# Fused attention and FFN loop on one core: the down and up projections, their operands' rounding and their PSUM banks placed elsewhere, the rescaling of the hidden values on GpSimd

### What does this kernel compute?

```python
h = h + attn(layernorm(h), ...)
h = h + ffn(layernorm(h), ...)

def attn(x, Wq, bq, Wk, bk, Wv, bv, Wout, bout):   # T=64 images attend to each other, B=196 tokens
    q = (x @ Wq.T + bq) * 16 ** -0.5               # 12 heads of 16
    k = x @ Wk.T + bk
    v = x @ Wv.T + bv
    ...
    probs = softmax(einsum('bqd,bkd->bqk', q, k))
    return einsum('bqk,bkd->bqd', probs, v) @ Wout.T + bout   # heads put together again

def ffn(x0, w1, b1, alpha_w1, alpha_a1, w2, b2, alpha_w2, alpha_a2):   # 192 -> 768 -> 192
    quant = lambda x, a: round(clip(x / a, -8, 7))
    x1 = quant(x0, alpha_a1.mean()) @ quant(w1, alpha_w1[:, None]).T
    x1 = gelu(x1 * alpha_w1 * alpha_a1.mean() + b1)          # exact gelu
    hq = quant(clip(x1, -10, 10), alpha_a2.mean())
    x2 = hq @ quant(w2, alpha_w2[:, None]).T
    return x2 * alpha_w2 * alpha_a2.mean() + b2
```

### Which lines change?

In `phase_c`, on each engine:

- PSUM: up's three pairs of matmuls write to banks 6, 1 and 2 instead of 1, 2 and 1; down writes to bank 7 instead of 5.
- TensorE: the xt transposes go from near the head of half-step i = 1 (ahead of the q projection) to behind the transposes of the probabilities; down goes from behind up to ahead of the xt transposes; the first up pair goes behind the v projection. Waits are adapted to the new banks.
- ScalarE: the two rescaling activations over the hidden values are gone; the copy of xq_t goes behind those of p_t.
- GpSimd: a new multiply and add over 128 x 1536 values does the rescaling, and it and the rounding to hq are in half-step i = 0 of the couple's next pass instead of i = 1; the last sum, h_new, comes over from VectorE.
- VectorE: clips go from i = 1 to i = 0, with limits for values not yet rescaled; the FFN layernorm's statistics go behind y; the rounding of the FFN's input (f_y, xq) goes from the end of i = 0 to the middle of i = 1; the scaling of down's result (o) goes ahead of the v sums, and the division of the attention sums (inv, a) goes to the end of each half-step.

Cut here: the declaration of semaphores and the arithmetic that prepares the clip limits.

```diff
 q_p, k_p = bank[1][:, 0:HG * 128], bank[2][:, 0:HG * 128]
-up_p = [bank[1], bank[2], bank[1]]
+up_p = [bank[6], bank[1], bank[2]]
 pt_p = [bank[4][:, 0:3 * 128], bank[5][:, 0:3 * 128]]
-down_p = bank[5][:, 0:2 * D].rearrange("p (c d) -> p c d", c=2)
+down_p = bank[7][:, 0:2 * D].rearrange("p (c d) -> p c d", c=2)
...
-                    if i == 0 and j == 1 and d[5]:
+                    if i == 0 and j == 2 and d[4]:
+                        pe.wait_ge(gelu_ready, (d[4][0] - 1) * HJ + 2)
+                    if i == 0 and j == 3 and d[5]:
...
                     last = pe.transpose(at_p[:, k, :], a[:, k * KP:(k + 1) * KP], ident[:])
                 last.then_inc(at_done, 1)
-            if i == 1 and d[3]:
-                n, p = d[3]
-                pe.wait_ge(xq_ready, n)
-                if s1:
-                    pe.wait_ge(yt_copied, s1[0])
-                if s3:
-                    pe.wait_ge(a_ready, s3[0] - 1)
-                for c in range(2):
-                    for k in range(KT):
-                        last = pe.transpose(xt_p[:, k, c * 128:(c + 1) * 128], xq[:, c, k * KP:(k + 1) * KP],
-                                            ident_h[:])
-                last.then_inc(xt_done, 1)
             if s1:
                 pe.wait_ge(yt_copied, s1[0])
                 if i == 0 and d[4]:
...
-                    pe.wait_ge(gelu_ready, d[4][0] * HJ)
+                    pe.wait_ge(gelu_ready, (d[4][0] - 1) * HJ + 4)
                 project_qk(*s1, w_q, q_p, q_done)
             if s4:
...
             if s1:
+                if i == 0 and d[4]:
+                    pe.wait_ge(gelu_ready, d[4][0] * HJ)
                 project_qk(*s1, w_k, k_p, k_done)
...
                 reuse(pe, a_ready, n, 4)
-                if i == 1 and d[3]:
-                    pe.wait_ge(xt_copied, d[3][0])
                 for k in range(KT):
                     last = pe.transpose(yt_p[:, k, :], y[:, k * KP:(k + 1) * KP], ident[:])
                 last.then_inc(yt_done, 1)
...
                     pe.wait_ge(diff_ready, s2[0])
-                elif i == 0 and d[5]:
-                    pe.wait_ge(o_ready, d[5][0])
                 for half in range(2):
...
                                             ident[:])
                     last.then_inc(pt_done, 1)
+            if i == 1 and d[4]:
+                n, p = d[4]
+                pe.wait_ge(hq_ready, n)
+                if s2:
+                    pe.wait_ge(diff_ready, s2[0])
+                else:
+                    reuse(pe, o_ready, n, 1)
+                for c in range(2):
+                    for j in range(HJ):
+                        last = pe.matmul(down_p[:, c, :], hq[:, p, j, c * 128:(c + 1) * 128], q2[:, j, :],
+                                         start=(j == 0), stop=(j == HJ - 1))
+                last.then_inc(down_done, 1)
             if i == 1 and d[3]:
-                pe.wait_ge(xt_copied, d[3][0])
-                if isinstance(d[3][0], int) and d[3][0] == 1:
-                    pe.wait_ge(weights_ready, 2)
-                if s1:
-                    pe.wait_ge(q_ready, s1[0])
-                elif d[4]:
-                    pe.wait_ge(gelu_ready, d[4][0] * HJ)
-                up(0)
+                n, p = d[3]
+                pe.wait_ge(xq_ready, n)
+                if s0:
+                    pe.wait_ge(yt_copied, s0[0])
+                for c in range(2):
+                    for k in range(KT):
+                        last = pe.transpose(xt_p[:, k, c * 128:(c + 1) * 128], xq[:, c, k * KP:(k + 1) * KP],
+                                            ident_h[:])
+                last.then_inc(xt_done, 1)
             if s1:
                 reuse(pe, v_ready, s1[0], 1)
...
             if i == 1 and d[3]:
+                n, p = d[3]
+                pe.wait_ge(xt_copied, n)
+                if isinstance(n, int) and n == 1:
+                    pe.wait_ge(weights_ready, 2)
+                if s2:
+                    pe.wait_ge(diff_ready, s2[0])
+                else:
+                    pe.wait_ge(gelu_ready, (n - 1) * HJ)
+                up(0)
                 if s1:
-                    pe.wait_ge(k_ready, s1[0])
+                    pe.wait_ge(q_ready, s1[0])
                 up(1)
             if s3:
                 n, p = s3
                 pe.wait_ge(pt_copied, n * 2)
-            if i == 1 and d[4]:
-                n, p = d[4]
-                pe.wait_ge(hq_ready, n)
-                for c in range(2):
-                    for j in range(HJ):
-                        last = pe.matmul(down_p[:, c, :], hq[:, p, j, c * 128:(c + 1) * 128], q2[:, j, :],
-                                         start=(j == 0), stop=(j == HJ - 1))
-                last.then_inc(down_done, 1)
-            if s3:
-                n, p = s3
                 reuse(pe, a_ready, n, 1)
                 if s0:
                     pe.wait_ge(yt_copied, s0[0])
...
             if i == 1 and d[3]:
-                pe.wait_ge(gelu_ready, (d[3][0] - 1) * HJ + 2)
+                if s1:
+                    pe.wait_ge(k_ready, s1[0])
                 up(2)
...
 @block.scalar
 def _(act):
-    def rescale(n, p, half):
-        G = g[:, p, 3 * half:3 * half + 3, :]
-        act.wait_ge(gelu_ready, (n - 1) * HJ + 3 * half + 3)
-        nc.scalar.activation(G, G, ACT.Identity, bias=levels[:, 2:3], scale=means[:, 3:4]).then_inc(scaled, 1)
     def body(*d):
         for i in range(2):
             s0, s1, s2, s3, s4 = tiles(d, i)
...
                 nc.scalar.copy(a_t[:], at_p).then_inc(at_copied, 1)
-            if i == 0 and d[4]:
-                rescale(*d[4], 0)
-            if i == 1 and d[3]:
-                n, p = d[3]
-                act.wait_ge(xt_done, n)
-                reuse(act, up_done, n * 3, 3)
-                nc.scalar.copy(xq_t[:], xt_p).then_inc(xt_copied, 1)
             if s1:
...
                 last.then_inc(q_ready, 1)
-            if i == 0 and d[4]:
-                rescale(*d[4], 1)
             if s2:
...
                 n, p = d[3]
+                act.wait_ge(xt_done, n)
+                reuse(act, up_done, n * 3, 3)
+                nc.scalar.copy(xq_t[:], xt_p).then_inc(xt_copied, 1)
                 if isinstance(n, int) and n == 1:
                     act.wait_ge(f_prepped, 1)
...
                 tt(h_b[:], h_res[:, p], b_out[:], ALU.add).then_inc(hb_ready, 1)
-            if i == 1 and d[3]:
+            if i == 0 and d[4]:
+                pool.wait_ge(clipped, d[4][0] * 2)
+                reuse(pool, down_done, d[4][0])
+            if i == 0 and d[3]:
                 n, p = d[3]
                 reuse(pool, hn_ready, n)
                 tt(f_hb[:, p, 0], h_mid[:, p, 0], b2[:], ALU.add)
-            if i == 1 and d[4]:
-                pool.wait_ge(clipped, d[4][0] * 2)
-                reuse(pool, down_done, d[4][0])
-            if i == 1 and d[3]:
+            if i == 0 and d[4]:
+                n, p = d[4]
+                q_steps.begin(pool)
+                q_steps.link(pool, ts(g[:, p], g[:, p], means[:, 3:4], ROUND, ALU.mult, ALU.add))
+                ts(hq[:, p], g[:, p], 1.0, -ROUND, ALU.mult, ALU.add).then_inc(hq_ready, 1)
+            if i == 0 and d[3]:
                 n, p = d[3]
                 tt(f_hb[:, p, 1], h_mid[:, p, 1], b2[:], ALU.add).then_inc(f_hb_ready, 1)
             if i == 1 and d[4]:
                 n, p = d[4]
-                ts(hq[:, p], g[:, p], 1.0, -ROUND, ALU.mult, ALU.add).then_inc(hq_ready, 1)
+                pool.wait_ge(o_ready, n)
+                pool.wait_ge(f_hb_ready, n)
+                if not (isinstance(n, int) and n <= 2):
+                    pool.wait_ge(stored[p], landed(n - 2, p, 4))
+                tt(h_new[:, p], o[:], f_hb[:, p], ALU.add).then_inc(hn_ready, 1)
     pipeline(pool, COUPLES, 6, body)
...
         G = g[:, p, 3 * half:3 * half + 3, :]
-        dve.wait_ge(scaled, (n - 1) * 2 + half + 1)
+        dve.wait_ge(gelu_ready, (n - 1) * HJ + 3 * half + 3)
         ts(G, G, levels[:, 0:1], levels[:, 1:2], ALU.min, ALU.max).then_inc(clipped, 1)
...
                 nc.vector.bn_aggr(mv[:, p, :], stats[:]).then_inc(mv_ready, 1)
-            if i == 0 and d[3]:
-                n, p = d[3]
-                f_front.begin(dve)
-                for c in range(2):
-                    last = nc.vector.bn_stats(f_stats[:, c, :], h_mid[:, p, c, :])
-                f_front.link(dve, last)
-                for c in range(2):
-                    last = nc.vector.bn_aggr(f_mv[:, p, c, :], f_stats[:, c, :])
-                last.then_inc(f_mv_ready, 1)
             if s2:
...
                     prepare_ffn()
+            if i == 0 and d[3]:
+                n, p = d[3]
+                f_front.begin(dve)
+                dve.wait_ge(mid_ready, n * 2)
+                for c in range(2):
+                    last = nc.vector.bn_stats(f_stats[:, c, :], h_mid[:, p, c, :])
+                f_front.link(dve, last)
+                for c in range(2):
```

(67 more changed lines are left out.)

### What did one profiled run look like?

The page is one execution under the profiler, slowest core; times in us unless marked ns, Lnnn a source line. Parts: engine busy times, 40 slices in busy tenths (PEclk is TensorE's granted clock), DMA queues, the critical chain, the costliest instruction groups (busy, mean ns, idle before and its releaser), DMA issues. The chain is left out here.

```text
span 3797.6 us, 85002 instructions
## 1 busy us (share of the span) xinstructions
PE 3344.7 (88%) x28408; PEld 2829.5 (75%) x28408; DVE 2506.4 (66%) x7207; ACT 1487.4 (39%) x3633; POOL 1589.2 (42%) x3853
## 2 busy tenths in 40 slices
PE   4999999999999999967999997788888888888886
PEld 3888888888888888755666665678778778777775
DVE  4787888888887666656777776555555555555554
ACT  2333333334333334312222222355455454455454
POOL 3555555555555555514555554322222222222222
PEclk8999999999999999978999999787887787878786
DMA  3111111111111111000111112000000000000000
GB/s 81 37 39 38 38 38 38 38 34 34 36 38 39 37 37 38 22 27 21 33 32 31 31 31 63 16 21 21 21 21 21 21 20 20 22 21 21 21 21 17
DMA packets 242041, 117.26 MB, mean 31 GB/s; under 512 B 139380, under 2 KB 240244, under 8 KB 241876
## 3 DMA queue, kind: packets, MB, share of 16 engines
q1 hardware_dynamic: 241972, 116.37, 12.5%
HBM read 80.82 MB, written 29.04 MB: 29 GB/s over the span
## 5 line engine op out<-in xcount | busy, mean ns | idle before, releaser
L475 PE MATMUL bank<-a_xf_t,a_w_gu 96*128 96x256 f32 x1568 | 378.8, 385 | 7.2 <-ACT a_xf_t L758 0.7
L1953 POOL TENSOR_TENSOR c_r<-c_mv,c_eps 128x1 f32<-128x1 f32 x98 | 18.7, 190 | 768.9 <-DVE c_mv L2037 768.9
L475 PEld LDWEIGHTS bank<-a_xf_t,a_w_gu 96*128 96x128 f32 x1568 | 284.3, 191 | 51.2 <-DVE a_gated L953 18.7
L1276 PE MATMUL bank<-b_w,b_y_t 96*128 96x384 f32 x784 | 290.7, 493 | 1.5 <-ACT b_y_t L1336 1.5
L1317 ACT ACTIVATE b_gelu<-b_z 128x384 f32<-128x384 f32 x196 | 102.4, 523 | 451.7 <-DVE b_z L1443 451.7
L1715 PE MATMUL bank<-c_y_t,c_w_q 96*128 96x128 f32 x1176 | 260.0, 406 | 0.5 <-ACT c_y_t L1899 0.5
L2091 DVE RECIPROCAL c_inv<-bank 128x12 f32<-128x12 f32 x98 | 22.8, 233 | 356.2 <-PE bank L1844 356.2
L1715 PEld LDWEIGHTS bank<-c_y_t,c_w_q 96*128 96x128 f32 x1176 | 243.7, 312 | 1.4 <-ACT c_y_t L1899 0.9
L529 PE MATMUL bank<-a_w_tok,a_pixels 128*128 128x192 f32 x1176 | 205.3, 332 | 34.8 <-DVE keep L939 33.6
L529 PEld LDWEIGHTS bank<-a_w_tok,a_pixels 128*128 128x128 f32 x1176 | 194.2, 194 | 39.8 <-DVE keep L939 33.6
L999 DVE TENSOR_TENSOR a_scores<-bank,a_mask 128x384 f32<-128x384 f32 x392 | 190.6, 548 | 41.6 <-PE bank L487 41.4
(11 more groups left out here) (314 smaller groups left out, 8574.6 us busy)
## 6 DMA issues: line engine op xcount, KB each, us to landing
residual<-a_h_new SPq DMA_DIRECT2D x49, 192.0 KB, 2.1
b_h_in<-residual SPq DMA_DIRECT2D x98, 96.0 KB, 1.9
residual<-b_h_new SPq DMA_DIRECT2D x98, 96.0 KB, 1.7
c_h_in<-residual SPq DMA_DIRECT2D x196, 48.0 KB, 2.1
c_h_res<-residual SPq DMA_DIRECT2D x196, 48.0 KB, 2.1
out<-c_h_new SPq DMA_DIRECT2D x196, 48.0 KB, 1.9
a_pixels<-pixels SPq DMA_DIRECT2D x14, 588.0 KB, 4.6
a_at_query<-a_line SPq DMA_DIRECT2D x98, 64.0 KB, 1.9
```

What stands on the lines that cost most here:

```text
L475: last = pe.matmul(gu_p[j % 2][:, part * N2:(part + 1) * N2], w_gu[:, k, part, j * 128:(j + 1) * 128], xf_t[:, k, :], start=(k == 0), stop ...
L1276: last = pe.matmul(up_p[half], y_t[:, p, k, :], w1[:, k, half * HALF:(half + 1) * HALF], start=(k == 0), stop=(k == KT - 1))
```

### What were the times without the change?

| What | Value |
|---|---|
| Median of three runs | 3795.52 us |
| Profiled execution, its own time | 3799.46 us |
| Span of that execution | 3797.6 us |
| TensorE (PE) busy over the span | 3344.7 us, 88% |
| VectorE (DVE) | 2506.4 us, 66% |
| ScalarE (ACT) | 1487.4 us, 39% |
| GpSimd (POOL) | 1589.2 us, 42% |
| Mean granted TensorE clock over the span | 0.904 of full speed |

### What was expected?

TensorE was taken to bound the loop, at a broken pace of 28.6 us per couple. Half of 9.2 us (3.8 idle, 5.4 half clock), written as 4.4 us, over 49 couples gave 215 us: 3580 us, range 3460 to 3720 us.

### Faster or slower?

The edit saved 5.5% of the run time.

The changed kernel takes 3590.91 us (median of four runs, 3588.12 to 3593.39) against 3799.02 us for the kernel before: a ratio of 0.9452, 95% interval 0.9434 to 0.947, or 208 us less. The forecast was 3580 us, in a range from 3460 to 3720 us.

What follows compares the result with a forecast made beforehand.

Steps and rivals of the forecast that it cites:

- this mechanism: In the touched loop: TensorE idles in waits for hq, xq and o, with half clock behind such pauses; change aims at all three.
- giving it no term: Rescaling: ScalarE loses 2.06 us per couple, GpSimd gains a pass estimated at 1.47 us; neither enters the sum per couple.
- all 3.8 us of idle per couple: TensorE's idle time, read as three waits per couple: 1.3 us hq, 0.95 us xq, 0.9 us o, each with some latency.
- half of 9.2 us per couple: Share of TensorE's idle and half-clock time taken as gain, written as 4.4 us, over 49 couples 215 us.
- 5.4 us of half clock: TensorE work in half-clock stretches behind pauses: (1 - 0.81) x 28.6 us per couple less at full clock.
- The half: Only half of 9.2 us counted, because VectorE's ring would leave new short waits, some still costing clock.
- the ring of scores, maxima, k and next scores through VectorE: VectorE keeps 15.4 us per couple and, in this ring with PE, becomes the next limit, leaving new short waits.
- GpSimd's wait for the clips (6.1 us per couple): GpSimd waits 6.1 us per couple for the clips alone, so it has room for the added pass and last sum.
- if waits and half clock both went: Full-gain case for a couple in the loop: 28.6 - 3.8 - 5.4 = 19.4 us.
- The way to the other side: Reordered VectorE stream makes PE wait at every scores stage, clock stays low: 1 us more per couple, 3845 us; slower 0.08.

### Why was the prediction right, and where a step missed?

- **The main cause.** In the kernel before, TensorE paused three times per couple, 1.3 us for hq (the rounded hidden values), 0.95 us for xq (the rounded FFN input) and 0.9 us for o (down's scaled result), and worked at half clock behind the pauses. The change removed all three and brought one of 2.4 us, at the v projection; 208 us is the net. The forecast named this mechanism, and the larger part of the price is the clock. The number that shows it: with the kernel before left as it was, and only dummy matmuls put into its pauses, the time was 3640.56 us instead of the 3795.86 us of the kernel before, run beside it (155 us less), and the loop's clock 0.98 instead of 0.81. The Trainium skill, "TensorE: Matmul & The Clock Gate", Part 1, says that the throttled state is the default and activity releases it; this run agrees, as dummy work in the pauses raised the clock to 0.98.
- **Which move paid.** The xq rounding and transposes put back alone in the changed kernel: 82 us slower, with a wait of 0.8 us back and the clock at 0.85 to 0.86 instead of 0.87 to 0.88. Clips, hq, down and o put back (beside a kernel with the rescaling on ScalarE, 3586.63 us): 68 us slower, net of a shorter pause ahead of v; the waits grew by 0.5 us per couple, the clock did not fall, and what the rest is stays open. Down's bank moved alone in the kernel before: 52 us faster, with as much waiting as before at a higher clock. The three come to 202 of 208 us; as they interact and were measured in different kernels, that is no exact split. The new bank and order of up, the later statistics and the division of the attention sums at the end of the half-step were not tried alone. The rescaling, put back on ScalarE: 3586.63 us against 3590.91, so its move is no part of the gain, as the forecast implied by giving it no term.
- **The idle time was read a little wrong.** The forecast put all 3.8 us of idle per couple on the three waits, with some latency around each. The three are 3.2 us; the rest is two waits that it didn't name, between 2600 and 3400 us of the kernel before:

```profile
PE bank L1751 <- DVE c_v L2102: 11.5, 28, 0.4
PE bank L1844 <- ACT c_p_t L1906: 5.7, 11, 0.7
```

  These are 0.4 and 0.2 us per couple, ahead of the transposes of a and of the product with v. Neither shows in the changed kernel between 2600 and 3400 us.
- **The sum.** The forecast took half of 9.2 us per couple (3.8 us of idle, 5.4 us of half clock) and wrote 4.4 us, 215 us in all, for 3580 us. Half of 9.2 is 4.6, which gives 225 us and 3570 us; the slip went towards the measured value by chance. Measured: 208 us, or 4.2 us as a mean of the 49 couples, but 28.6 - 23.9 = 4.7 us in the steady loop: the forecast took a steady gain for all 49, and filling and draining gave less. From the windows of 2800 to 3200 us, idle went from 3.8 to 0.108 x 23.9 = 2.6 us, and the clock's share from 5.4 to (1 - 0.88) x 23.9 = 2.9 us. So about two thirds of what those two terms gave (2.5 of 3.7 us) is clock. The remaining 1.0 us is a term that the forecast held fixed: the couple's work at full clock, 19.4 us before and 23.9 - 2.6 - 2.9 = 18.4 us after. PE's busy time is modelled, and why it fell is open.
- **The half was a judgment, its reason was wrong, and that the number came so close is partly luck.** The forecast said that the ring of scores, maxima, k and next scores through VectorE would leave several short waits. What came was one wait of 2.4 us, at the v projection, with no wait for k at all and 0.5 us for a in 6 couples only. VectorE wasn't the limit: it waited for TensorE 173.2 us ahead of its v sums between 2600 and 3400 us. The forecast looked at GpSimd's wait for the clips (6.1 us per couple) and called it room; it missed the order there. The FFN statistics had moved behind y on VectorE, GpSimd waited for them to make f_r (the FFN layernorm's scale), and h_b (residual plus bias), which h_mid needs, stood behind f_r. With h_b moved ahead of f_r and nothing else, the kernel took 3410.46 us, 180 us less again, at a clock of 1.00. The forecast's "if waits and half clock both went", 19.4 us, was nearly reached there, with 20.0 us per couple in the steady loop, 1.3 us of them idle.
- **The way to the other side** (TensorE waiting for k or a at every scores stage) didn't occur: between 2600 and 3400 us TensorE of the changed kernel waited 3.1 us in all for a, and never for k.

### What carries over to other kernels?

Price a TensorE pause inside a busy loop by what the granted clock does behind it, not by its length alone: in the kernel before, half clock cost 5.4 us per couple by the forecast's estimate and the pauses 3.8 us. A cheap test is to fill the pauses with dummy matmuls; if the kernel gets faster while each pause with its filling stays as long, the clock is the price. And after reordering an in-order engine, follow each small operation that others need (here h_b, 0.6 us) to what now stands ahead of it: idle time on that engine says nothing about it.

### What did the runs show of the hardware that was not expected?

- **The clock doesn't follow the length of a pause alone.** In the changed kernel a pause of 2.2 us (3031.9 to 3034.1) was followed by full clock, one of 2.6 us before it and one of about 2.7 us after it by stretches of about 9 and 7 us at half clock. That isn't a matter of 2.2 against 2.6 us: with the rescaling on ScalarE a pause of 2.2 us (3023.8 to 3026.0) was followed by 6.8 us at a mean clock of 0.53. With h_b ahead of f_r a pause of up to 1.0 us per couple left the clock at 1.00 between 2800 and 3200 us, while in the kernel before a pause of about 1 us for xq was followed by half clock. What decides was not tried.
- **Small GpSimd operations got slower beside VectorE's clips.** In the changed kernel f_r's first two operations stand beside VectorE's clips in time and take 536 and 1016 ns:

```profile
L1954 POOL TENSOR_TENSOR c_f_r<-c_f_r,c_power 128x2 f32<-128x2 f32 x34 | 34.5, 1016 | 2.7
...
L1953 POOL TENSOR_TENSOR c_f_r<-c_f_mv,c_eps 128x2 f32<-128x2 f32 x33 | 17.7, 536 | 84.2 <-DVE c_f_mv L2069 84.2
```

  In the kernel before they took 194 and 705 ns, and with clips, hq, down and o moved back to the other half-step 195 and 705 ns again. The third operation of f_r, which starts when the clips are over, takes 197 ns in the changed kernel and 196 ns in the one before. The Trainium skill, "GPSIMD Engine Reference", section 1, states that GpSimd's SBUF interfaces are shared with VectorE, with contention beside some of its instructions; the difference between these runs agrees, (536 - 195) + (1016 - 705) = 652 ns, all of it ahead of h_b in the changed kernel, so that, by this estimate, it delays h_mid by as much.
